# Audio tower block: the FFN's token rows gathered by TensorE matmuls instead of GpSimd's indirect DMAs, with all steps unrolled and the FFN one step later

## The chip, the cores and the metric

One core of a Trainium2 chip runs the whole program. The metric is the device time of one execution in microseconds; the time of a version is the median of its runs.

## What is computed

The input is x, 32 batches of 375 tokens of 128 features, fp32. Three parts follow one another:

```
h = relu(concat(x[t], x[t+1], x[t+2]) @ W_tok.T + b_tok)          # 373 tokens
n = layernorm(h)
scores = (n @ W_qk @ n.T) / sqrt(128) + 0.5 * (j - i), causal
h = h + softmax(scores) @ (n @ W_v.T + b_v)
n2 = layernorm(h)
aff = softmax(n2 @ W_gate)                       # 16 experts
gating, index = top_k(aff.T, 46)                 # 46 tokens for each expert of each batch
x_in = n2[index]                                 # the gather
x_e = gelu(x_in @ w1[e] + b1[e]) @ w2[e] + b2[e]
out = h;  out[index] += gating * x_e             # the scatter
```

## The kernel before

The five engines and the DMA queue each run one list of instructions in order and wait for one another by semaphores. All are written as *steps* j = 0 to 45. A step works on several batches at once, each a stage further: the input and projection of batch j (`x`), attention scores of batch j-1 (`a`), softmax times values of batch j-2 (`c`), router of batch j-3 (`r`). After every eight batches (a *group*) one step transposes the affinities (`t`), two steps run top-k on VectorE (`top_first`, `top_last`: nine operations each, over 373 columns), one builds tables of indices and gates (`tables`). From step 14 on, each step also does one *pair* of experts for one group (`f` = j-14, 32 pairs in all: 4 groups x 8 pairs). A pair has two halves, a and b, of one expert each, with 8 x 46 = 368 token slots, in three tiles of 128, 128 and 112 rows. Steps 14 to 34 so hold both attention work and a pair ("mixed steps"), steps 35 to 45 only a pair (the tail). Long runs of equal steps are hardware loops (`Fori` in `steps`).

Around the change, for each half:

- SP stores the normalised rows xn2 of each batch into HBM (`store_rows`, L320 to L324), beside the rows of h that go to the output.
- VectorE copies the half's row numbers (`next_indices`, L827); GpSimd fetches the rows with three indirect DMAs (`gather`, L416) one step ahead, from HBM into xg; TensorE transposes them (`gather_transpose`, L539) into a PSUM bank; ScalarE copies them to xgT with a factor 0.5 (`copy_gathered`, L705).
- TensorE multiplies by w1 (`ffn1`, L546); ScalarE adds the bias (L713), squares (L719); VectorE forms the argument of tanh (`gelu_argument`, L882), ScalarE takes tanh (L724), VectorE forms the hidden rows (`hidden`, L890); TensorE multiplies by w2 (`ffn2`, L559); ScalarE applies the gates (`weigh`, L684, tiles y_a and y_b).
- GpSimd adds the rows into the output with three indirect DMAs (`scatter`, L432). Since both halves and all pairs add into the same rows, each scatter waits until the one before it has landed: the a half of pair f for `scattered[1]` of pair f-1, the b half of f for `scattered[0]` of f. VectorE writes the gates and scatter indices (`scatter_table`, L874 and L876), and waits for the scatter of the same half of the pair before.

GpSimd's order in a step is: gather a for the next pair, scatter b of the last pair, gather b, scatter a of this pair. In TensorE's step the transposes of gathered a rows stand ahead of the attention probabilities' transposes, and those of b ahead of the product with the values (PV, L618). After that come q (L626), the transposes of x (L480), the scores (L528), v (L640), ffn2 of a, the projection (L492) and ffn2 of b. VectorE's step begins with the copy of hres (L942), takes the maximum of the logits (L957), subtracts it (L965), does the statistics of h (L810), adds attention to h (L986), and ends with the normalisation (L918).

## Time and profile before

| | |
|---|---|
| Median of 3 runs | 799.39 us (799.25 to 800.19) |
| Span of the profiled execution | 798.7 us |
| TensorE matmuls busy | 540.6 us (68%) |
| VectorE busy | 408.5 us (51%) |
| ScalarE busy | 341.6 us (43%) |
| GpSimd busy | 528.7 us (66%) |
| HBM read and written | 27.15 and 24.47 MB |

The profile is of one execution. Busy times are of instructions of that engine; an indirect DMA on GpSimd counts as busy while GpSimd prepares it, and not while the data move. The granted clock is TensorE's: 1.00 is 2.4 GHz, 0.50 is 1.2 GHz. A time from one row's start to the next row's start is what an instruction costs its queue; the durations of neighbours overlap a little.

### The profile page before, as it was taken

The numbers are of one execution on the slowest core, as the hardware profiler recorded it, in microseconds if no ns is written. First come the engines' busy times: TensorE is split into PE (matmuls) and PEld (weight loads), VectorE is DVE, ScalarE is ACT, GpSimd is POOL, SyncE is SP. The second block draws the span as 40 slices with busy tenths as digits, with TensorE's granted clock in tenths as the row PEclk, the third lists the DMA queues.
The fourth block names the chain that finished last, engine by engine and source line by source line (L and its number), as shares of the span: only waits on it lengthen the run. The fifth ranks groups of instructions, "written<-read, shape, count | busy, mean of one in ns | idle before, by whom it ended". The sixth has DMA issues, their size and how long they took to land.

```text
span 798.7 us, 12745 instructions
## 1 busy us (share of the span) xinstructions
PE 540.6 (68%) x3197; PEld 431.6 (54%) x3197; DVE 408.5 (51%) x1957; ACT 341.6 (43%) x932; POOL 528.7 (66%) x403
## 2 busy tenths in 40 slices
PE   4499999799776978887778787754545444444430
PEld 4377777689665867676667676543333222222220
DVE  5777778977555875555568565543431111111110
ACT  1244454457555555555546555443222222322220
POOL 8400000048888888888888888888888888888864
PEclk9699999999898888888889898886555555555555
DMA  1012212135444444444444444444333333333332
GB/s 47 11 40 58 58 50 56 44 95 101 90 89 85 83 88 83 81 80 83 80 83 82 85 88 72 75 72 73 55 57 54 51 51 51 55 53 51 51 33 21
DMA packets 91616, 52.19 MB, mean 65 GB/s; under 512 B 12153, under 2 KB 88495, under 8 KB 91567
## 3 DMA queue, kind: packets, MB, share of 16 engines
q0 software_dynamic: 32768, 24.14, 22.8%
q1 hardware_dynamic: 58802, 27.52, 12.5%
q8 instruction: 18, 0.29, 0.2%
q14 instruction: 28, 0.23, 0.1%
HBM read 27.15 MB, written 24.47 MB: 65 GB/s over the span
## 4 chain that ended last, share of the span: by engine, by line
POOL 40%; issue 27%; DVE 12%; PE 10%; DMA 9%; POOLq 1%; ACT 1%; DVEq 0%; SPq 0%; ACTq 0%
POOL out L432 27%; POOL xg_a L416 7%; POOL xg_b L416 6%; DMA out<-y_a,scatter_idx 5%; DMA out<-y_b,scatter_idx 4%; PE bank L618 3%; DVE xn L918 2%; PE bank L492 1%; DVE h L986 1%; PE bank L582 1%; DVE stats L810 1%; PE bank L517 1%; DVE sq L904 1%; PE bank L528 1%; DVE probs L932 1%
## 5 line engine op out<-in xcount | busy, mean ns | idle before, releaser
L416 POOL DMA_INDIRECT xg_a<-xn_rows,gather_idx x96 | 101.0, 1053 | 166.8 <-DMA xn_rows<-xn 133.8
L432 POOL DMA_INDIRECT out<-y_a,scatter_idx x96 | 154.4, 1608 | 31.8 <-issue 26.4
L432 POOL DMA_INDIRECT out<-y_b,scatter_idx x96 | 150.7, 1570 | 34.1 <-issue 31.5
L471 PE MATMUL bank<-bias_rows,ones_bf 96*128 96x128 bf16 (+3 forms) x384 | 91.3, 238 | 42.2 <-ACT y_a L684 18.6
L416 POOL DMA_INDIRECT xg_b<-xn_rows,gather_idx x96 | 95.9, 999 | 29.3 <-issue 29.3
L874 DVE COPY gate<-tab_gate 128x3 f32<-128x3 f32 (+1 forms) x64 | 12.2, 191 | 197.5 <-DMA out<-y_b,scatter_idx 184.8
L539 PE MATMUL bank<-ident,xg_b 128*128 128x128 f32 (+1 forms) x96 | 26.5, 411 | 90.5 <-DMA xg_b<-xn_rows,gather_idx 90.5
L492 PE MATMUL bank<-w_tokT,xT 128*128 128x128 f32 x576 | 80.1, 288 | 0.0
L539 PEld LDWEIGHTS bank<-ident,xg_b 128*128 128x128 f32 (+1 forms) x96 | 16.2, 206 | 117.6 <-DMA xg_b<-xn_rows,gather_idx 114.3
L471 PEld LDWEIGHTS bank<-bias_rows,ones_bf 96*128 96x128 bf16 (+1 forms) x384 | 43.8, 114 | 66.2 <-issue 33.2
L492 PEld LDWEIGHTS bank<-w_tokT,xT 128*128 128x128 f32 x576 | 73.8, 196 | 1.2
L618 PE MATMUL bank<-v,probsT 128*128 128x128 f32 x384 | 68.2, 346 | 4.1 <-DVE r_exp L965 3.7
L618 PEld LDWEIGHTS bank<-v,probsT 128*128 128x128 f32 x384 | 64.9, 260 | 6.7 <-issue 3.9
L684 ACT ACTIVATE y_b<-bank,gate 128x128 f32<-128x128 f32 (+1 forms) x96 | 28.3, 370 | 71.0 <-DVE scatter_idx L876 71.0
L605 PE MATMUL bank<-ident,xn 128*128 128x128 f32 x96 | 21.3, 341 | 54.7 <-DVE xn L918 45.4
L918 DVE TENSOR_SCALAR xn<-h,mv,rstd 128x128 f32<-128x128 f32 x192 | 55.5, 363 | 1.6 <-DVE rstd L911 0.4
L731 ACT ACTIVATE probs<-probs,neg_max 128x128 f32<-128x128 f32 (+2 forms) x96 | 47.7, 502 | 9.2 <-DVE neg_max L1030 8.8
L986 DVE SCALAR_TENSOR_TENSOR h<-bank,row_inv,hres 128x128 f32<-128x128 f32 x96 | 27.7, 344 | 46.7 <-PE bank L618 46.5
L528 PE MATMUL bank<-xnT,qT 128*128 128x128 f32 (+2 forms) x192 | 49.0, 392 | 3.6 <-ACT qT L763 3.6
L810 DVE BATCH_NORM_STATS2 stats<-h 128x6 f32<-128x128 f32 x192 | 43.3, 281 | 9.3 <-ACT h L749 7.3
L559 PE MATMUL bank<-w_b,hidT_b 128*128 128x128 f32 (+1 forms) x192 | 46.6, 368 | 0.0
L559 PE MATMUL bank<-w_a,hidT_a 128*128 128x128 f32 (+1 forms) x192 | 45.8, 362 | 0.0
(123 smaller groups left out, 1216.4 us busy)
## 6 DMA issues: line engine op xcount, KB each, us to landing
xs<-in_x SPq DMA_DIRECT2D x32, 128.0 KB
out<-h SPq DMA_DIRECT2D x32, 128.0 KB
xn_rows<-xn SPq DMA_DIRECT2D x32, 128.0 KB
w_a<-in_L_ffn_w SPq DMA_DIRECT2D x64, 64.0 KB
w_b<-in_L_ffn_w SPq DMA_DIRECT2D x64, 64.0 KB
xs<-in_x SPq DMA_DIRECT2D x32, 59.5 KB
out<-h SPq DMA_DIRECT2D x32, 58.5 KB
xn_rows<-xn SPq DMA_DIRECT2D x32, 58.5 KB
```

Of the source, the lines that this page charges most:

```text
L416: pool.indirect_dma_start(out=xg[half][0:n, tt, :], out_offset=None, in_=xn2_rows[g], in_offset=bass.IndirectOffsetOnAxis(ap=gather_idx[0: ...
L432: pool.indirect_dma_start(out=out_rows, out_offset=bass.IndirectOffsetOnAxis(ap=scatter_idx[0:n, half, tt:tt + 1], axis=0), in_=y[half][0: ...
L471: return mm(out_ap, ones_bf[:, 0:out_ap.shape[0]], bias_rows[:, col], start=start, stop=False)
L492: last = mm(tile, xT[:, tt * P + k:tt * P + k + P], w_tokT[:, k * D:(k + 1) * D], start=False, stop=(k == CTX - 1))
L528: last = mm(ps_s[i][:, off:off + SW[tt]], qT[:, tt * P:(tt + 1) * P], xnT[:, 0:SW[tt]], start=True, stop=True)
L539: last = tr(ps_f[half][:, tt * P:tt * P + n], xg[half][0:n, tt, :], ident[0:n, 0:n])
L559: last = mm(tile, hidT[half][:, tt * P:tt * P + n], w2_sb[half][:, :], start=False, stop=True)
L618: last = mm(ps_v[:, tt * P:(tt + 1) * P], probsT[:, SO[tt] // P + k, :], v[:, k, :], start=(k == 0), stop=(k == tt))
L731: A(tile, tile, ACT.Exp, bias=neg_max[:, tt:tt + 1], accum_out=row_sum[:, tt:tt + 1]).then_inc(exp_done, 1)
L810: last = V.bn_stats(stats[:, side, tt, :], src[:, tt, :])
L918: last = V.tensor_scalar(dst[:, tt, :], src[:, tt, :], mv[:, k, 0:1], rstd[:, k:k + 1], ALU.subtract, ALU.mult)
L986: last = V.scalar_tensor_tensor(h2[:, tt, :], ps_v[:, tt * P:(tt + 1) * P], row_inv[:, tt:tt + 1], hres[:, tt, :], ALU.mult, ALU.add)
```

## The change

GpSimd's gathers are gone, and xn2 is no longer stored to HBM. VectorE's normalised rows of the last three groups are kept in SBUF (`xn2` grows to 3 groups x 8 batches x 3 tiles). In their place:

- SP loads the token numbers that top-k chose, for four experts and four batches at a time (a *half*, 4 x 4 x 46 = 736 numbers), the same to all 128 partitions (`load_chosen`, 368 KB into SBUF).
- VectorE compares these 736 numbers with the number of each partition's row, once for each of the three tiles of tokens; the result `pick` is 1 where the row is chosen, else 0 (`make_pick`, L834).
- TensorE multiplies the kept rows (as weights) with `pick`, 184 columns at a time, three tiles summed, four batches of a half: 12 matmuls a step, in two banks of 6 (`gather`, L528). What comes out is already transposed. ScalarE copies it (`copy_picked`, L705). Two steps fill the rows for four experts, that is for two pairs.
- The pair is done one step later (`f` = j-15), the steps run to j = 46, and the halves' work (`half` = j-13) begins with step 13.
- In the steps: `ffn1` of a moves to the front of TensorE's step, bias and square of a to the front of ScalarE's; `ffn1` of b stands ahead of PV; gelu's argument and the hidden rows of a come a place earlier on VectorE; ScalarE copies x (`copy_x`) after the second tanh instead of before it. All loops are unrolled.

```diff
-            def gather(f, half, g):
-                pool.wait_ge(gather_idx_ready[half], f + 1)
-                if not first(f):
-                    pool.wait_ge(xg_transposed, f * 2 - 1 + half)
-                alone(pool)
-                for tt in range(TILES):
-                    n = ROWS[tt]
-                    pool.indirect_dma_start(
-                        out=xg[half][0:n, tt, :], out_offset=None, in_=xn2_rows[g],
-                        in_offset=bass.IndirectOffsetOnAxis(ap=gather_idx[0:n, half, tt:tt + 1], axis=0)) \
-                        .then_inc(gathered[half], 16)
...
-                if at.prepares:
-                    gather(0 if at.f is None else at.f + 1, 0, at.next_group)
-                if at.f is not None and not first(at.f):
-                    scatter(at.f - 1, 1)
-                if at.prepares:
-                    gather(0 if at.f is None else at.f + 1, 1, at.next_group)
                 if at.f is not None:
+                    if not first(at.f):
+                        scatter(at.f - 1, 1)
                     scatter(at.f, 0)
...
+            def load_chosen(n):
+
+                if n >= 2:
+                    sp.wait_ge(pick_ready, n - 1)
+                q, half = n // 2 % (E // QUAD), n % 2
+                rows = slots_dram[2].rearrange("(e g) s -> e g s", g=G)
+                sp.dma_start(chosen[n % 2].rearrange("p e g s -> p e (g s)"),
+                             rows[q * QUAD:(q + 1) * QUAD, half * G // 2:(half + 1) * G // 2, :]
+                             .rearrange("e g s -> e (g s)").partition_broadcast(P)).then_inc(chosen_loaded[n % 2], 16)
...
+                def make_pick():
...
+                    dve.wait_ge(chosen_loaded[n % 2], n // 2 * 16 + 16)
+                    if n >= 2:
+                        dve.wait_ge(picked, n * 2 - 2)
+                    for tt in range(TILES):
+                        last = V.tensor_scalar(pick[n % 2][:, tt, :, :, :].rearrange("p e g s -> p (e g s)"),
+                                               chosen[n % 2].rearrange("p e g s -> p (e g s)"),
+                                               token_of_row[:, tt:tt + 1], None, ALU.is_equal)
+                    last.then_inc(pick_ready, 1)
...
+                def gather(bank):
+
+                    n = at.half
+                    pe.wait_ge(pick_ready, n + 1)
+                    if f is not None:
+                        pe.wait_ge(u_copied, f * 2 + bank + 1)
...
+                    for i in range(2):
+                        g = half * G // 2 + bank * 2 + i
+                        for tt in range(TILES):
+                            last = mm(ps_f[bank][:, i * QUAD * CAP:(i + 1) * QUAD * CAP]
+                                      .rearrange("p (e s) -> p e s", e=QUAD),
+                                      xn2[:, group % XN2_GROUPS, g, tt, :], pick[n % 2][:, tt, :, bank * 2 + i, :],
+                                      start=(tt == 0), stop=(tt == TILES - 1), is_transpose=GATHER_AS_TRANSPOSE)
+                    last.then_inc(picked, 1)
```

How the instructions stand now. On TensorE, the first part of a mixed step before (from the transposes of xn2 to q):

```order
L569 MATMUL bank<-ident,xn 128x128 x3
L539 MATMUL bank<-ident,xg_a 128x128 x2
L539 MATMUL bank<-ident,xg_a 128x112
L517 MATMUL bank<-ident,probs 128x128 x6
L582 MATMUL bank<-w_gate_sb,xn2T 128x16 x3
L605 MATMUL bank<-ident,xn 128x128 x3
L546 MATMUL bank<-xgT_a,w_a 128x368
L539 MATMUL bank<-ident,xg_b 128x128 x2
L539 MATMUL bank<-ident,xg_b 128x112
L618 MATMUL bank<-v,probsT 128x128 x6
L626 MATMUL bank<-xnT,w_qk_sb 128x384
L546 MATMUL bank<-xgT_b,w_b 128x368
```

The same part of the changed kernel (the lines L564, L501, L577, L600, L614 and L622 are L569, L517, L582, L605, L618 and L626 of before):

```order
L564 MATMUL bank<-ident,xn 128x128 x3
L540 MATMUL bank<-xgT,w_a 128x368
L501 MATMUL bank<-ident,probs 128x128 x6
L577 MATMUL bank<-w_gate_sb,xn2T 128x16 x3
L600 MATMUL bank<-ident,xn 128x128 x3
L528 MATMUL bank<-pick,xn 128x184 x6
L540 MATMUL bank<-xgT,w_b 128x368
L614 MATMUL bank<-v,probsT 128x128 x6
L622 MATMUL bank<-xnT,w_qk_sb 128x384
L528 MATMUL bank<-pick,xn 128x184 x6
```

Both gathers' transposes are gone; six gather matmuls stand between the transposes of xn and PV, and six between q and the transposes of x.

On VectorE, the start of a mixed step before (hres to the attention sum, then gelu's argument of a):

```order
L942 COPY hres<-hnext 128x384
L947 RECIPROCAL row_inv<-row_sum 128x3
L952 COPY hnext<-h 128x384
L957 TENSOR_REDUCE r_max<-bank 128x3
L961 TENSOR_SCALAR half_b<-b1T 128x2
L965 TENSOR_TENSOR r_exp<-bank,r_max 128x48
L827 COPY gather_idx<-tab_idx 128x3 x2
L810 BN_STATS stats<-h 128x6 x3
L815 BN_AGGR mv<-stats 128x2 x3
L986 SCALAR_TENSOR_TENSOR h<-bank,row_inv,hres 128x128 x3
L882 SCALAR_TENSOR_TENSOR gelu_in_a<-u_sq_a,u_a 128x368
```

The same place in a step of the changed kernel that also builds tables (L846, L847):

```order
L953 COPY hres<-hnext 128x384
L958 RECIPROCAL row_inv<-row_sum 128x3
L963 COPY hnext<-h 128x384
L968 TENSOR_REDUCE r_max<-bank 128x3
L972 TENSOR_SCALAR half_b<-b1T 128x2
L976 TENSOR_TENSOR r_exp<-bank,r_max 128x48
L846 CAST tab_idx<-bank 128x48
L847 COPY tab_gate<-bank 128x48
L834 TENSOR_SCALAR pick<-chosen,token_of_row 128x736 x3
L812 BN_STATS stats<-h 128x6 x3
L817 BN_AGGR mv<-stats 128x2 x3
L893 SCALAR_TENSOR_TENSOR gelu_in_a<-u_sq_a,u_a 128x368
```

The compares took the place of the two index copies, behind the logits' reduction and subtraction.

## Rows read from the trace of the kernel before

**Rows 1.** The page, part 4: the chain that ended last, by engine.

```profile
POOL 40%; issue 27%; DVE 12%; PE 10%; DMA 9%; POOLq 1%; ACT 1%; DVEq 0%; SPq 0%; ACTq 0%
```

**Rows 2.** Windows: length, each engine's busy us, granted clock, DMA share, GB/s.

```profile
180.00:200.00 20.00, 19.36 (x160) 17.83 (x158) 14.52 (x78) 14.96 (x44) 16.00 (x13) 1.00 0.52 101
...
280.00:400.00 120.00, 95.45 (x613) 82.83 (x614) 69.25 (x361) 64.97 (x181) 97.44 (x75) 0.85 0.46 83
...
580.00:680.00 100.00, 47.49 (x149) 28.36 (x149) 20.26 (x72) 28.86 (x71) 81.41 (x62) 0.50 0.35 53
```

**Rows 3.** Timeline, GpSimd, mixed steps: start us, length us, engine, line, operation.

```profile
299.47 1.62 POOL L432 DMA_INDIRECT out<-y_a,scatter_idx  x1 [0.30 <-issue]
...
305.12 1.03 POOL L416 DMA_INDIRECT xg_a<-xn_rows,gather_idx  x1 [0.30 <-issue]
...
309.28 1.62 POOL L432 DMA_INDIRECT out<-y_b,scatter_idx  x1 [0.30 <-issue]
...
318.77 1.62 POOL L432 DMA_INDIRECT out<-y_a,scatter_idx  x1 [0.30 <-DVE gather_idx L827]
```

**Rows 4.** Timeline, the end: the first instruction of each of the last three scatters.

```profile
772.55 1.56 POOL L432 DMA_INDIRECT out<-y_b,scatter_idx  x1 [2.58 <-DMA out<-y_a,scatter_idx]
...
780.36 1.56 POOL L432 DMA_INDIRECT out<-y_a,scatter_idx  x1 [2.60 <-DMA out<-y_b,scatter_idx]
...
788.46 1.56 POOL L432 DMA_INDIRECT out<-y_b,scatter_idx  x1 [2.89 <-issue]
```

**Rows 5.** Timeline, TensorE, one mixed step without a pause; the last row begins the next.

```profile
184.56 0.49 PE L569 MATMUL bank<-ident,xn 128*128 128x128 f32 x3
...
186.81 0.78 PE L546 MATMUL bank<-xgT_a,w_a 128*128 128x368 f32 x2
187.43 0.48 PE L539 MATMUL bank<-ident,xg_b 128*128 128x128 f32 x3
187.75 1.51 PE L618 MATMUL bank<-v,probsT 128*128 128x128 f32 x12
189.10 0.81 PE L626 MATMUL bank<-xnT,w_qk_sb 128*128 128x384 f32 x2
189.75 0.78 PE L546 MATMUL bank<-xgT_b,w_b 128*128 128x368 f32 x2
...
197.32 0.49 PE L569 MATMUL bank<-ident,xn 128*128 128x128 f32 x3
```

**Rows 6.** VectorE and ScalarE in that step; then single lines: minimum, median, maximum ns.

```profile
186.88 0.21 DVE L965 TENSOR_TENSOR r_exp<-bank,r_max 128x48 f32<-128x48 f32 x1
...
194.19 0.88 ACT L684 ACTIVATE y_a<-bank,gate 128x128 f32<-128x128 f32 x3
...
L942 DVE COPY hres<-hnext x32: 343/351/354, 39.3 to 529.0; 128x384 f32<-128x384 f32 x32
...
L882 DVE SCALAR_TENSOR_TENSOR gelu_in_a<-u_sq_a,u_a x32: 527/532/554, 177.3 to 768.1; 128x368 f32<-128x368 f32 x32
...
L874 DVE COPY gate<-tab_gate x64: 157/169/406, 180.1 to 779.7; 128x3 f32<-128x3 f32 x38, 128x3 f32 x26
...
L918 DVE TENSOR_SCALAR xn<-h,mv,rstd x192: 327/342/667, 29.7 to 541.4; 128x128 f32<-128x128 f32 x192
```

**Rows 7.** Timeline: starts of steps; plain (113, 123), top-k (135, 148), steps 13, 14.

```profile
113.09 0.55 PE L569 MATMUL bank<-ident,xn 128*128 128x128 f32 x3 [0.25 <-DVE xn L918]
...
123.73 0.55 PE L569 MATMUL bank<-ident,xn 128*128 128x128 f32 x3 [0.17 <-DVE xn L918]
...
135.26 0.35 DVE L942 COPY hres<-hnext 128x384 f32<-128x384 f32 x1
...
148.04 0.35 DVE L942 COPY hres<-hnext 128x384 f32<-128x384 f32 x1
...
159.60 0.55 PE L569 MATMUL bank<-ident,xn 128*128 128x128 f32 x3 [1.35 <-DVE xn L918]
...
171.74 0.55 PE L569 MATMUL bank<-ident,xn 128*128 128x128 f32 x3
```

More of the change, by code:

```diff
@@ L377, in _ @@
                     .then_inc(b2_loaded, 16)
-            steps(sp, step)
+            steps(step)
             sp.wait_ge(scattered[1], NF * 48)
@@ L606, in step @@
                     last.then_inc(xn_transposed, 1)
+                if at.half is not None:
+                    gather(0)
                 if f is not None:
-                    ffn1(0)
-                    gather_transpose(1)
+                    ffn1(1)
                 if c is not None:
@@ L626, in step @@
                     mm(ps_q[:, 0:SP], w_qk_sb[:, :], xnT[:, :], start=True, stop=True).then_inc(q_done, 1)
-                if f is not None:
-                    ffn1(1)
+                if at.half is not None:
+                    gather(1)
                 if at.next_x is not None:
@@ L660, in step @@
                     last.then_inc(aff_transposed, 1)
-            steps(pe, step)
+            steps(step)
         @block.scalar
@@ L756, in step @@
                 if f is not None:
-                    copy_gathered(1)
-                    bias(0)
-                    square(0)
+                    tanh(0)
+                if at.half is not None:
+                    copy_picked(0)
+                if f is not None:
+                    bias(1)
+                    square(1)
                 if a is not None:
@@ L763, in step @@
                     A(qT[:, :], ps_q[:, 0:SP], ACT.Copy, scale=SCALE).then_inc(q_copied, 1)
-                if f is not None:
-                    tanh(0)
-                    bias(1)
                 if r is not None:
@@ L771, in step @@
                 if f is not None:
-                    square(1)
+                    tanh(1)
+                if at.half is not None:
+                    copy_picked(1)
                 if at.next_x is not None:
                     copy_x(at.next_x)
-                if f is not None:
-                    tanh(1)
                 if a is not None:
@@ L782, in step @@
                     weigh(f, 0)
-            steps(act, step)
+            steps(step)
             weigh(NF - 1, 1)
@@ L969, in step @@
                     make_tables(at.tables)
-                if at.prepares:
-                    next_indices(0)
-                    next_indices(1)
+                if at.half is not None:
+                    make_pick()
                 if x is not None:
@@ L977, in step @@
                 top_k(4)
+                if f is not None:
+                    gelu_argument(0)
                 if c is not None:
@@ L996, in step @@
                 top_k(6)
-                if f is not None:
-                    hidden(0)
                 top_k(7)
@@ L1086 @@
     out = nc.dram_tensor("out_0", (batch, rows, d), f32, kind="ExternalOutput").ap()
-    group = 128 // experts
-    xn2_rows = [nc.dram_tensor(f"xn2_rows_{i}", (group * rows, d), f32).ap() for i in range(batch // group)]
-    slots_dram = nc.dram_tensor("slots_scratch", (2, 128, rows // experts * 2), f32).ap()
-    audio_tower_block(nc, *args, out, xn2_rows, slots_dram)
+    slots_dram = nc.dram_tensor("slots_scratch", (3, 128, rows // experts * 2), f32).ap()
+    audio_tower_block(nc, *args, out, slots_dram)
     r = _run(nc, [arrays], core_ids=[0])
```

199 lines of the change are left out of this document (99 added, 100 removed).

## The prediction, made before the changed kernel ran

> **What bounds the kernel now.** I read the page first. TensorE is busy for 68% of the span and GpSimd for 66%, yet in the chain that ended last GpSimd's instructions hold 40% and "issue" another 27%, and TensorE 10% [rows 1]. So I looked at the stages [rows 2]. Up to 160 us no pair of experts is in work. From 280 to 400 GpSimd is busy for 97.4 of 120 us, TensorE for 95.5 at a granted clock of 0.85. From 580 on only the FFN is left, TensorE stands at clock 0.50, and GpSimd is busy for 81.4 of 100 us. The queue of GpSimd in the mixed stretch shows why [rows 3]: a scatter of three instructions, a gather of three, a scatter, a gather, with no hole but the 0.30 us between any two. From one scatter of y_a to the next are 318.77 - 299.47 = 19.3 us, and that is one pair. 32 pairs of 19.3 us are 618 us of the 798.7.
>
> What comes next if GpSimd's issue gets shorter stands in two other places. At the end no gathers are left, and each scatter waits for the one before it to land (the code's wait, since both add into the same rows): from first instruction to first instruction they stand 780.36 - 772.55 = 7.81 and 788.46 - 780.36 = 8.10 us apart [rows 4]. **A pair of scatters can't come faster than 15.9 us**, gathers or none. And at 184 us, before the scatters had filled the queue, TensorE ran a whole step with an FFN pair back to back at full clock, in 197.32 - 184.56 = 12.76 us [rows 5].
>
> **The change, part by part.**
>
> GpSimd. Six gathers a pair go, 64 groups in all: in rows 3 a group costs 309.28 - 305.12 = 4.16 us of the queue. Were the queue the only limit, a pair would fall from 19.3 to about 11 us. But the wait for landing then shows: 15.9.
>
> TensorE, a step with a pair. Removed are two transposes of gathered rows, 187.75 - 187.43 = 0.32 us each [rows 5]: -0.64. Added are 12 fp32 matmuls of 184 columns. In rows 5 six matmuls of 128 columns take 189.10 - 187.75 = 1.35 us, 0.225 each, and one of 384 takes 189.75 - 189.10 = 0.65; on the line between them one of 184 is 0.32. 12 x 0.32 = 3.8. The queue's work is 12.76 - 0.64 + 3.82 = 15.9 us, just the scatters' own pace.
>
> VectorE. Added are three compares of 736 elements a step. None is in the trace, so I bound them. A copy of 384 fp32 elements in SBUF takes 0.35 us, one of 3 takes 0.17, so 736 would take 0.53 at that rate; a two-input operation of 368 takes 0.53, and at its rate 736 would take 0.91 [rows 6]. I take the copy, being the nearest in form (one tensor in, SBUF to SBUF): three back to back 1.5 us, at the other rate 2.6. Two index copies go (0.3).
>
> Where they stand is worse than what they cost. They come behind the reduction of the logits, and the first half of the gather on TensorE, which now stands ahead of PV, waits for them. In rows 6 r_exp is taken from 186.88; 0.12 later the compares could begin, end at 188.5 and release TensorE at about 188.65. TensorE has by then transposed xn (it started the next matmul at 186.81 [rows 5]). So it stands for 1.85 us in every step, and behind it in its queue PV, q, scores and all the rest. The second half of the gather finds its matrix ready and covers ScalarE's copy of q. **A mixed step: 15.9 + 1.85 = 17.8 us**, 1.5 less than 19.3. Its FFN operations on ScalarE are only moved: copy_x now stands behind tanh of the second half, and by my count gets there as the projection needs it. VectorE's own work, with waits, was within the 12.76 us and has room. The load of the chosen indices (368 KB, on SP's queue behind the w1 loads) is asked for more than half a step ahead of its use; the stores of xn2 (186 KB a step) go. I put both at nothing; their cover is that half step, some 9 us.
>
> Top-k steps. Two steps of eight carry nine more VectorE operations each. Without FFN such a step takes 148.04 - 135.26 = 12.78 us against 10.6 for a plain one (123.73 - 113.09) [rows 7]. Until now they hid under GpSimd's 19.3. Four such operations stand ahead of the compares: two hide behind the wait for the logits, two push them by some 0.9 us, and one behind the first bias add pushes gelu, tanh and copy_x by about 0.7. 19.4 us, for four steps.
>
> FFN one step later. Steps 13 and 14 get the gather, and the pair starts with step 15. Step 13 began at 159.60, step 14 at 171.74 [rows 7]. Step 13 grows by its wait for the chosen indices and the gather (1.9 + 1.9, part of it hidden) from 12.1 to about 17.5; step 14 from 10.6 to 15.5, the compares and the first half ahead of PV (3.3) and the second half ahead of the scores (1.5). Step 15 starts at 192.6 us; today the first pair started at 171.7.
>
> **The sum**, in the time of the profiled execution:
> - step 15 starts at 192.6;
> - steps 15 to 30 are 12 x 17.8 + 4 x 19.4 = 291.2: step 31 starts at 483.8;
> - y_a of a step was ready 195.07 - 184.56 = 10.5 us after TensorE began the step [rows 5, 6]; with 5.0 us more in TensorE's queue ahead of it, less 0.3 for the missing transposes of x, and 0.3 for GpSimd's start, the scatter of pair 16 begins at 483.8 + 15.5 = 499.3;
> - step 31 has no projection (nine matmuls of 128 columns, 2.0 us by rows 5), which takes TensorE under the scatters' pace, and from then on the scatters' chain is the bound: 31 more scatters at 7.955, 246.6 us, so the last begins at 745.9;
> - from its first instruction to the end of the span today are 798.7 - 788.46 = 10.2 us [rows 4]: span 756.1.
>
> The median of the runs shown, 799.39, is 0.7 above the profiled span of 798.7, so **757 us**.
>
> **A rule weighed.** In the mixed stretch GpSimd is busy for 97.4 of 120 us [rows 2], yet the 32 copies of hres on VectorE take between 343 and 354 ns, not one longer; a normalisation reaches 667 ns where the median is 342 [rows 6]. The Trainium skill (SBUF — State Buffer, "Who interferes with whom") says that a VectorE copy or tensor_scalar in its two-port mode and a GpSimd instruction exclude each other from a shared pair of ports, the later one standing for the whole of the other. By that rule the compares and the scatters would hold each other up: the copies don't bear it out as a full block, the longest normalisation fits it in part.
>
> **The rivals.**
> - *VectorE's compares hold GpSimd's scatters back, or run at the slower rate.* For: in the steps bound by the scatters (31 to 44 of those with compares) they come right as a scatter starts; if GpSimd stands for all of their 1.5 us, 14 steps add 21 us. At the slower rate the 18 steps with mixed work grow by 1.1 us, 20 us. Against: the copies above. Time 770 to 785. The full block is what the rule of the Trainium skill on the shared ports (SBUF — State Buffer, "Who interferes with whom") would make of it.
> - *No stall: the step runs at 15.9 us*, if the compares get ahead (VectorE early) or TensorE's columns are cheaper than the line. 16 steps less 1.85, and the top-k steps less part of theirs: about 35 us less, 722. Against: the order puts the logits ahead of the compares in the same step; nothing lets them run early.
> - *TensorE drops to its lower clock in the mixed steps* (1.2 instead of 2.4 GHz, granted 0.85 on average today with gaps of several us). Its queue would take 16 x 0.15 = 2.4 us more, 40 in all, 795. Against: with 90% of the step busy it looks like the stretch from 180 to 200, where 1.00 was granted [rows 2]. A tenth of it lies in my range.
> - *Slower than before.* Each of the three compares stands behind a whole scatter instruction of 1.6 us, and TensorE stands behind them: up to 4.8 us a step. A step of more than 17.8 + (799.4 - 757) / 18 = 20.2 us makes the kernel slower than before, so from 2.4 us of such blocking, and with all of it 840. Against it speak the steady copies in rows 6, beside a GpSimd that was busy four fifths of the time. The late start of the FFN (21 us) is what makes it possible at all.
>
> **How the numbers follow.** The forecast (mixed steps of 17 to 18.5 us set by TensorE, then the scatters' chain, whose landing may take 0.2 us more with loads beside it than in rows 4: 743 to 769) 0.52; the rival of 770 to 785 0.2; no stall 0.1; lower clock and other small stalls, 785 to 797, 0.07; slower 0.08; within 0.2%, which is about what a measurement of this kernel can tell from no change, 0.03. Faster 0.89. The range from 728 to 785 leaves out most of the no-stall case and the three last, about 0.2.
>
> **What would show it.** In the profile after: scatters in the last 240 us stand 7.8 to 8.2 us apart, with GpSimd waiting some 2.6 us before each; TensorE idles 1.5 to 2 us before the first gather matmul of each mixed step, released by the compares; the granted clock is 0.95 or more from 200 to 480; a compare takes 0.53 us (0.9 would be the rival); the 12 gather matmuls take 3.8 us; the first scatter starts at about 208. The forecast is wrong if mixed steps stand more than 19 us apart, or if scatter instructions run beyond 1.7 us in the tail.

## The result: 779.26 us, faster, but by less than half of what was forecast

| | before | forecast | measured |
|---|---|---|---|
| median, us | 799.39 | 757.0 (728 to 785) | 779.26 (775.82 to 779.95, 5 runs) |
| ratio to before | | 0.947 | 0.974, 95% interval 0.972 to 0.976 |
| span of the profiled execution, us | 798.7 | 756.1 | 774.0 |

The kernel is faster, by 20 us. Forecast were 42. The profiled execution is the quickest of the five, 775.82 us. They are spread over 4 us, those of the kernel before over 1.

The chain that ended last (the profile after, part 4) has changed its holder. GpSimd had 40% and "issue" 27% of it [rows 1]. Now:

```profile
PE 49%; DVE 16%; DMA 12%; POOL 12%; issue 8%; ACT 2%; POOLq 0%; SPq 0%; DVEq 0%; ACTq 0%
```

Four rows of GpSimd's timeline cut the span into the parts of the forecast: the first scatter of the kernel, that of pair 16 (first half), and the last two.

```profile
206.61 1.79 POOL L420 DMA_INDIRECT out<-y_a,scatter_idx  x1 [176.86 <-ACT y_a L680]
...
517.19 1.60 POOL L420 DMA_INDIRECT out<-y_a,scatter_idx  x1 [4.28 <-ACT y_a L680]
...
755.32 1.55 POOL L420 DMA_INDIRECT out<-y_a,scatter_idx  x1 [2.56 <-DMA out<-y_b,scatter_idx]
...
762.97 1.55 POOL L420 DMA_INDIRECT out<-y_b,scatter_idx  x1 [2.46 <-DMA out<-y_a,scatter_idx]
```

The first one starts at 206.6 (about 208 was forecast), and from the second to the last there are 762.97 - 517.19 = 245.8 us (forecast 246.6), with a wait of about 2.5 us for the landing before each (2.58 to 2.89 at the end of the kernel before [rows 4]). Only the piece between is wrong: the scatter of pair 16 came at 517.2, not 499.3. **The 17.9 us that the span is over the forecast all lie in the mixed steps.** The windows of steps 15 to 30 and of these 31 scatters (columns as in [rows 2]: length, busy us and instructions of each engine, granted clock, DMA share, GB/s):

```profile
188.35:501.12 312.77, 279.71 (x1884) 252.26 (x1885) 212.40 (x986) 166.18 (x463) 142.09 (x91) 0.93 0.39 72
517.19:762.97 245.78, 145.67 (x736) 121.26 (x734) 85.87 (x285) 91.25 (x231) 144.37 (x93) 0.80 0.39 61
```

Steps 15 to 30 take 312.8 us, not 291.2. Two of them, one behind the other, show what happens. Windows from the first transpose of one step to that of the next:

```profile
382.14:399.96 17.82, 16.11 (x119) 14.55 (x118) 12.06 (x59) 10.29 (x29) 9.34 (x7) 1.00 0.45 79
399.96:419.79 19.83, 18.13 (x123) 16.32 (x122) 12.11 (x58) 10.51 (x29) 9.55 (x7) 0.91 0.40 72
```

The first is 17.82 us long; the forecast had 17.8. The second is 2.0 us longer, at a granted clock of 0.91. It has three more matmuls at its end, the transposes of the affinities, which take 0.33 us; the other 1.7 us are not due to more work. TensorE's timeline in both (start, length, engine, line, operation, count, and the idle time before it with what ended it):

```profile
384.33 0.53 PE L600 MATMUL bank<-ident,xn 128*128 128x128 f32 x3
386.56 2.14 PE L528 MATMUL bank<-pick,xn 128*128 128x184 f32 x12 [1.71 <-DVE pick L834]
388.54 0.78 PE L540 MATMUL bank<-xgT,w_b 128*128 128x368 f32 x2
389.15 1.50 PE L614 MATMUL bank<-v,probsT 128*128 128x128 f32 x12
...
391.14 2.03 PE L528 MATMUL bank<-pick,xn 128*128 128x184 f32 x12
393.01 0.48 PE L464 MATMUL bank<-ident,xs 128*128 128x128 f32 x3
...
402.15 0.53 PE L600 MATMUL bank<-ident,xn 128*128 128x128 f32 x3
404.38 3.33 PE L528 MATMUL bank<-pick,xn 128*128 128x184 f32 x12 [1.70 <-DVE pick L834]
407.50 1.32 PE L540 MATMUL bank<-xgT,w_b 128*128 128x368 f32 x2
408.66 1.50 PE L614 MATMUL bank<-v,probsT 128*128 128x128 f32 x12
...
419.46 0.48 PE L654 MATMUL bank<-ident,aff 128*128 128x128 f32 x3
```

TensorE transposes xn and stands for 1.7 us until VectorE has made `pick`. In the first step it goes on at full speed: six gather matmuls (12 records) in 2.14 us, 0.78 for the next two. In the second the same two groups take 3.33 and 1.32 (from start to start 1.69 us more: 4.28 instead of 2.59), and then PV is back at 1.50, its length at full clock. So between 404.38 and 408.66 TensorE was for part of the time at the lower of its two levels, 1.2 GHz instead of 2.4. Over the 16 steps 15 to 30, windows like these two show a granted clock of 0.85 to 0.92 in 11 of them and 1.00 in five. In the twelve ordinary steps the waits do not tell the two kinds apart: 1.1 to 1.9 us where the clock stays, 1.1 to 2.1 where it falls. The four top-k steps, with 2.6 us of wait, are all among the 11. What decides between two steps with the same wait stays open.

VectorE's side of that wait, in the first of the two steps, and then the compare over the whole kernel (minimum, median and maximum in ns):

```profile
384.76 0.21 DVE L976 TENSOR_TENSOR r_exp<-bank,r_max 128x48 f32<-128x48 f32 x1
384.89 1.62 DVE L834 TENSOR_SCALAR pick<-chosen,token_of_row 128x736 f32<-128x736 f32 x3
```

```profile
L834 DVE TENSOR_SCALAR pick<-chosen,token_of_row x96: 582/596/917, 159.2 to 709.0; 128x736 f32<-128x736 f32 x96
```

The compares stand where the forecast put them, right behind r_exp, and take 0.60 us each.

### The profile page after: what moved, and what is told of

Same layout as the page of the kernel before. It is cut to its first block, busy times and chain, and to the rows that moved or that the text cites. A ratio compares the mean times of both kernels' runs of the same rounds, so it can differ in the third digit from the quotient of the medians.

```text
span 774.0 us, 12332 instructions
## 1 busy us (share of the span) xinstructions
PE 592.4 (77%) x3773; PEld 515.8 (67%) x3773; DVE 453.3 (59%) x1994; ACT 343.5 (44%) x932; POOL 325.7 (42%) x212
## 4 chain that ended last, share of the span: by engine, by line
PE 49%; DVE 16%; DMA 12%; POOL 12%; issue 8%; ACT 2%; POOLq 0%; SPq 0%; DVEq 0%; ACTq 0%
PE bank L528 12%; POOL out L420 12%; PE bank L476 8%; DMA out<-y_a,scatter_idx 6%; PE bank L614 6%; DMA out<-y_b,scatter_idx 5%; PE bank L512 5%; DVE pick L834 4%; PE bank L553 3%; PE bank L540 3%; PE bank L636 3%; PE bank L622 2%; PE bank L501 2%; PE bank L577 2%; PE bank L455 2%
## 5 line engine op out<-in xcount | busy, mean ns | idle before, releaser
L528 PE MATMUL bank<-pick,xn 128*128 128x184 f32 x768 | 171.6, 385 | 90.0 <-DVE pick L834 81.7
L528 PEld LDWEIGHTS bank<-pick,xn 128*128 128x128 f32 x768 | 154.3, 233 | 114.8 <-DVE pick L834 92.1
L455 PE MATMUL bank<-bias_rows,ones_bf 96*128 96x128 bf16 (+1 forms) x384 | 86.2, 224 | 40.4 <-ACT y_a L680 23.6
L714 ACT ACTIVATE u_a<-bank,half_b 128x368 f32<-128x368 f32 x32 | 18.1, 567 | 90.2 <-issue 51.5
L614 PEld LDWEIGHTS bank<-v,probsT 128*128 128x128 f32 x384 | 49.0, 198 | 12.3 <-DVE r_exp L976 5.6
L705 ACT ACTIVATE xgT<-bank 128x368 f32<-128x368 f32 x64 | 30.1, 470 | 59.9 <-PE bank L528 59.9
L834 DVE TENSOR_SCALAR pick<-chosen,token_of_row 128x736 f32<-128x736 f32 x96 | 55.0, 628 | 0.3 <-DMA chosen<-slots_scratch 0.2
L812 DVE BATCH_NORM_STATS2 stats<-h 128x6 f32<-128x128 f32 x192 | 43.3, 281 | 19.7 <-ACT h L751 18.2
L614 PE MATMUL bank<-v,probsT 128*128 128x128 f32 x384 | 50.3, 282 | 3.6 <-DVE r_exp L976 3.2
L943 DVE CUSTOM_DVE_ANT_0 probs<-bank,dist_bias 128x128 f32<-128x128 f32 (+2 forms) x96 | 40.6, 423 | 19.0 <-PE bank L512 18.5
L725 ACT ACTIVATE tanh_out_b<-gelu_in_b 128x368 f32<-128x368 f32 x32 | 16.3, 510 | 71.8 <-DVE gelu_in_b L893 71.8
L893 DVE SCALAR_TENSOR_TENSOR gelu_in_b<-u_sq_b,u_b 128x368 f32<-128x368 f32 x32 | 17.2, 538 | 44.0 <-ACT u_sq_b L720 44.0
```

The source lines that it names most:

```text
L455: return mm(out_ap, ones_bf[:, 0:out_ap.shape[0]], bias_rows[:, col], start=start, stop=False)
L528: last = mm(ps_f[bank][:, i * QUAD * CAP:(i + 1) * QUAD * CAP] .rearrange("p (e s) -> p e s", e=QUAD), xn2[:, group % XN2_GROUPS, g, tt, : ...
L614: last = mm(ps_v[:, tt * P:(tt + 1) * P], probsT[:, SO[tt] // P + k, :], v[:, k, :], start=(k == 0), stop=(k == tt))
L705: A(xgT[n // 2 % 2][:, g:g + 2, :, :].rearrange("p g e s -> p (g e s)"), ps_f[bank][:, 0:2 * QUAD * CAP], ACT.Copy, scale=0.5).then_inc(xg ...
L812: last = V.bn_stats(stats[:, side, tt, :], src[:, tt, :])
L834: last = V.tensor_scalar(pick[n % 2][:, tt, :, :, :].rearrange("p e g s -> p (e g s)"), chosen[n % 2].rearrange("p e g s -> p (e g s)"), t ...
```

## The experiments

The theory after this reading: (1) the mixed step is the forecast's, and what is missing is the clock after TensorE's wait for the compares; (2) at the end the scatters' chain is the bound. Rivals: the compares also cost through GpSimd's ports; the delay of the FFN or the unrolling changed something else; it is the load of the step, not the wait, that sets the clock.

**e2: useless work in the wait.** Six fp32 matmuls with the identity into columns that nobody reads, between the transposes of xn and the gather, in each of the 20 steps that have both. They stand ahead of the signal for which ScalarE's copy of xnT waits, so that copy comes later too. Nothing else is changed; the kernel does strictly more.

```diff
                     for tt in range(TILES):
                         last = tr(ps_q[:, tt * P:(tt + 1) * P], xn[:, tt, :], ident[:, :])
+                    if at.half is not None:
+                        for _ in range(6):
+                            last = mm(ps_q[:, SP:SP + P], ident[:, :], ident[:, :], start=True, stop=True)
                     last.then_inc(xn_transposed, 1)
```

> Six matmuls without use (128x128, fp32, the identity by itself, into spare columns) stand behind the transposes of xn in each step with a gather and attention work, so that TensorE works for 1.35 of the 1.7 us that it waits for the compares; the compares stay where they are. Theory (the missing part of the prediction is the lower clock that follows the wait): the first six gather matmuls take 2.1 us in each ordinary step and never 3.3, all ordinary mixed steps take 17.8 to 18.0 us, the granted clock from 200 to 480 rises from 0.94 to 0.99, and the span falls from 774 to 756, the predicted number. Rival (the gather after the wait is slow since VectorE has just written its operand, or for traffic): 3.3 us stay, and the span stays at 774 or grows.

Measured: 755.35 us (753.77 to 756.01), ratio 0.9445 (0.9426 to 0.9464): 24 us less than the changed kernel, by adding 120 useless matmuls. A row of its timeline of TensorE, and its line of granted clocks in 40 slices, in tenths (part 2 of the page):

```profile
356.13 2.14 PE L528 MATMUL bank<-pick,xn 128*128 128x184 f32 x12 [0.36 <-DVE pick L837]
```

```profile
PEclk9699999899999999999999999999987887888655
```

The wait is down to 0.36 us in most steps (0.6 in two ordinary steps, 1.27 in the top-k steps), and the gather takes at most 2.14 in each of the 16 steps. Ordinary steps are 17.82 to 18.2 us, the top-k steps 19.2 to 19.4 (forecast 19.4), and steps 15 to 30 take 293.0 us where the forecast said 291.2. This window of e2 covers steps 15 to 30:

```profile
187.36:480.40 293.04, 281.12 (x2076) 256.36 (x2077) 212.33 (x986) 163.85 (x463) 142.60 (x91) 1.00 0.43 77
```

**e10: the same work behind the wait.** The control. If the share of busy time kept the clock up, the place of the matmuls would not matter. There are six in each of 21 steps, 126 in all, one step more than in e2.

```diff
                     pe.wait_ge(pT_copied, c * 2 + 2)
+                    if at.half is not None:
+                        for _ in range(6):
+                            mm(ps_v[:, 0:P], probsT[:, 0, :], v[:, 0, :], start=True, stop=True)
                     for tt in range(TILES):
```

> The changed kernel, with the same amount of useless work as in e2_fill (six fp32 matmuls of 128 columns in each step with a pair, 1.5 us there), but behind the first half of the gather, ahead of PV, where TensorE does not wait: the control for e2_fill. Theory (what matters is that e2_fill's matmuls stand in TensorE's wait for the compares): the wait stays 1.7 us, the clock is at its low level after it in about every second mixed step as before, first gather matmuls of 3.3 us included, and each of the 16 mixed steps is 1.3 to 1.5 us longer: 779.3 + 21 to 24 = 800 to 803. Rival (it is the share of the step in which TensorE has work that keeps the clock, wherever the work stands): all ordinary mixed steps at a granted clock of 1.00 and 17.8 + 1.4 = 19.2 us, so nearly the time of the changed kernel, 776 to 782.

Measured: 802.69 us (796.07 to 807.76, 10 runs), ratio 1.003 (1.000 to 1.006). As the theory expected, and 47 us behind e2 with the same work in each mixed step. TensorE's timeline:

```profile
385.25 3.40 PE L528 MATMUL bank<-pick,xn 128*128 128x184 f32 x12 [1.71 <-DVE pick L837]
388.44 1.25 PE L540 MATMUL bank<-xgT,w_b 128*128 128x368 f32 x2
389.52 1.50 PE L614 MATMUL bank<-v,probsT 128*128 128x128 f32 x12
390.86 1.50 PE L617 MATMUL bank<-v,probsT 128*128 128x128 f32 x12
```

The added work (L614) costs its 1.3 us a step, the wait is 1.71 as before, and the slow gather behind it comes in 10 of the 16 steps.

**e3: the compares twice.** It doubles the suspected wait. A second set of three compares into a tile that nobody reads stands ahead of the real ones.

```diff
+                    for tt in range(TILES):
+                        V.tensor_scalar(unused[:, tt, :], ..., token_of_row[:, tt:tt + 1], None, ALU.is_equal)
                     for tt in range(TILES):
                         last = V.tensor_scalar(pick[n % 2]...
```

> Each step makes its three compares twice, the first time into a tile that nobody reads, so that TensorE waits longer by 1.65 us. Theory (wait plus clock): every mixed step now pays for the lower clock, so a mixed step takes 17.8 + 1.65 + 1.7 = 21.2 us, the 16 of them 2.2 us more than now on average, and the two steps before the first pair 1.7 each: 774 + 38 = 812. If the clock had no part: 18 x 1.65 = 30 more, 804. If the wait were not on the path that sets the step: below 780.

Measured: 833.3 us (831.99 to 833.97), ratio 1.043 (1.041 to 1.045). The direction was right, the size was not: the profiled span is 830.2 us, 56 more than the 774.0 of the changed kernel, where 38 were expected.

```profile
374.20 3.82 PE L529 MATMUL bank<-pick,xn 128*128 128x184 f32 x12 [3.24 <-DVE pick L838]
```

With a wait of 3.24 us in the ordinary steps (2.6 behind the top-k steps, 4.15 in them) the clock was low (0.84 to 0.92) in every mixed step, and these were 20.8 to 23.8 us long. Steps 15 to 30 take 352.5 us instead of 312.8, 39.7 more, where 35 were expected. Steps 31 to 33 became 19.5 to 20.7 us long, over the scatters' pace, so that they too counted; I had left those out. From step 31 to the end are 12.3 us more than in the changed kernel.

**e1: the compares ahead of the logits' maximum.** It was expected to leave no wait.

```diff
                 top_k(1)
+                if at.half is not None:
+                    make_pick()
                 if r is not None:
...
-                if at.half is not None:
-                    make_pick()
```

> The three compares are moved ahead of the logits' maximum on VectorE, into the 1.7 us in which VectorE waits for the logits; nothing else changes. Theory (the mixed steps of the changed kernel are long because TensorE stands 1.7 us for the compares, and because its clock then often falls for some 3.4 us): the wait goes, the clock stays at 1.00, a mixed step falls from 19.0 on average to 16.0 or 16.2, top-k steps to 17.5, and the scatters' chain of 15.9 becomes the bound: 16 steps x 3 us, the span falls from 774 to about 727. Rival (the steps are long for the gather matmuls themselves): only the 1.7 us go and slow gathers of 3.3 us remain, 747. Second rival (something else is late next): no change, 770 to 779.

Measured: 762.75 us (759.86 to 767.5), ratio 0.956 (0.952 to 0.961). Faster, but its span of 758.5 is far from 727. The wait did not go, it changed its owner. TensorE's timeline of an ordinary step, and a row of the waits between 188 and 486 us (waiter, line, what it waited for, us in all, times, longest):

```profile
342.81 2.11 PE L528 MATMUL bank<-pick,xn 128*128 128x184 f32 x12 [0.78 <-ACT u_a L714]
```

```profile
ACT u_a L714 <- DVE half_b L974: 38.3, 16, 3.9
```

The gather now waits 0.78 us for ScalarE's u_a, which reads the bank that the gather is to write, and u_a waits for `half_b`, the halved bias, which VectorE makes only behind the logits' maximum. The ordinary steps from 16 to 30, with waits of 1.2 us at most, ran at clock 1.00 (17.15 us, most of them); the top-k steps, with 2.2 to 2.9 us of wait, at 0.85 to 0.92 (20.5 to 22.6 us).

**e7: the bias moved as well.**

```diff
+                if f is not None:
+
+                    V.tensor_scalar(half_b1[:, :], b1T[:, bass.ds(pair(f)[1], 2)], 0.5, None, ALU.mult) \
+                        .then_inc(pair_ready, 1)
                 if c is not None:
 
                     dve.wait_ge(h_kept, c + 1)
...
+                if at.half is not None:
+                    make_pick()
...
                 if r is not None:
```

Both are taken out of their old places.

> The changed kernel, with VectorE's three compares ahead of the logits' maximum (as in e1_pick_early) and also the halved bias of the FFN (half_b) first in the step, since in e1_pick_early TensorE no longer waited for the compares but for ScalarE's u_a, which waits for half_b. Theory (a wait of TensorE of more than about 0.8 us in a mixed step is what costs the clock, so with no wait none is lost): TensorE waits less than 0.3 us before the first gather matmul, ordinary mixed steps are 17.15 - 0.78 = 16.4 us at a granted clock of 1.00, top-k steps 17.5 to 18.5; steps 15 to 30 take 12 x 16.4 + 4 x 18 = 269 us instead of 296.8 in e1_pick_early, and the time is 762.75 - 28 = 735 (728 to 740), below e2_fill's 755.35. Rival (in the top-k steps the clock falls for another reason, such as TensorE's later waits in these steps): ordinary steps 16.4, top-k steps 20 to 22 as in e1_pick_early, about 745 to 752. Second rival (u_a is bound by another input and the wait stays): 760.

Measured: 742.96 us (741.61 to 745.85), ratio 0.930 (0.927 to 0.933). Most of the gain came; 8 us did not. The wait for u_a ahead of the first half is gone, but the ordinary steps average 17.2 us, not 16.4, and VectorE shows a wait that was not there before. Its timeline, and the row for it in the waits between 188 and 470 us:

```profile
328.63 0.17 DVE L884 COPY gate<-tab_gate 128x3 f32<-128x3 f32 x1 [1.30 <-DMA out<-y_b,scatter_idx]
...
330.48 1.61 DVE L834 TENSOR_SCALAR pick<-chosen,token_of_row 128x736 f32<-128x736 f32 x3
```

```profile
DVE gate L884 <- DMA out<-y_b,scatter_idx: 8.9, 7, 1.6
```

With steps of some 16 us, the scatter of the last pair has not landed when VectorE wants to overwrite its gate and indices, and xn and the compares are queued behind that copy.

**e11: gate and indices twice, by the parity of the pair.**

```diff
-        scatter_idx = sb("scatter_idx", [P, 2, TILES], I32)
-        gate = sb("gate", [P, 2, TILES])
+        scatter_idx = sb("scatter_idx", [P, 4, TILES], I32)
+        gate = sb("gate", [P, 4, TILES])
...
-                    if not first(f):
-                        dve.wait_ge(scattered[half], f * 48)
-                        dve.wait_ge(y_ready, f * 2 - 1 + half)
+                    if f > 1:
+                        dve.wait_ge(scattered[half], f * 48 - 48)
+                        dve.wait_ge(y_ready, f * 2 - 3 + half)
```

> e7_both_early (742.96 us, not the 735 expected) with the gate and index tables of the scatters kept twice, by the parity of the pair. In e7_both_early's trace a new wait stands ahead of the compares: VectorE's copy of the gate of the second half waits for the scatter of the pair before to land, 8.9 us in 7 of the steps 15 to 30, and the normalisation of xn, half_b and the compares stand behind it. Theory (that wait is what makes the ordinary steps 17.2 instead of 16.4 us): it is gone, TensorE's wait before the gather shrinks, and with it most of the low clock; steps 15 to 30 take 281.0 - 8.9 to 14 us, the tail is as before: 729 to 734 us. Rival (the scatters' own pace of 15.9 us for a pair is already the limit, and the wait only moves to ScalarE's y or to GpSimd): 739 to 743.

Measured: 734.64 us (733.55 to 737.77), ratio 0.918 (0.916 to 0.920), the best of the versions that compute everything, and just above the 729 to 734 that was expected. Seven of the twelve ordinary steps now take 15.85 to 16.05 us. TensorE's timeline in one of them:

```profile
360.18 0.53 PE L600 MATMUL bank<-ident,xn 128*128 128x128 f32 x3
360.54 2.04 PE L528 MATMUL bank<-pick,xn 128*128 128x184 f32 x12
```

No wait at all. This is the 15.9 us that the forecast had as TensorE's queue and as the scatters' pace. The clock is low in two of the 16 steps, each the one behind a pair of top-k steps, where TensorE stood for about 3 us ahead of its transposes.

**e8: e7 and the useless matmuls of e2 together.**

> e7_both_early (742.96 us) with the six useless matmuls of e2_fill ahead of the gather. There five of the 16 mixed steps have no wait ahead of the gather, the others 0.2 to 1.5 us, and three are at a low clock (0.91 to 0.92, 20.55, 19.28 and 19.68 us). Theory: the 1.5 us of useless work cost what the wait doesn't hide, about 16 x 1.5 - 9.9 (the sum of the waits) = 14 us, and give back some 1.7 us in each of the three: 743 + 14 - 5 = 752 (747 to 756), so filling does not pay once the wait is short. Rival (the clock of those three steps costs more than their length shows, or the steps are held by something else than TensorE's queue): 735 to 743, a better version still.

Measured: 749.51 us (748.5 to 750.99), ratio 0.938 (0.936 to 0.940), 6.6 us slower than e7 and inside the expected range. The clock is at 1.00 in all 16 mixed steps, but each now holds 1.3 us more of work. Filling pays only while there is a long wait to fill.

**e4 and e5: the unrolling and the delay by themselves**, both on the kernel before, with its gathers. e4 turns the planner's list of loop starts into all steps:

```diff
-            starts = (0, 1, 2, 3, 10, 11, 12, 13, 14, 15, 16, 18, 19, 20, 21, 22, 26, 27, 28, 29, 30, 31, 32, 33, 34,
-                      35, 36, 37, 38, last, last + 1)
+            starts = tuple(range(last + 2))
```

> The kernel before with its step loops unrolled and nothing else. The theory gives the unrolling no part: 798.5 to 799.5, within 0.2% of before. Rival: loops cost or save some tenths of a microsecond a step; 0.3 us in each of 46 steps would show as 785.

e5 adds to that the pair one step later:

```diff
-                    f=j - 14 if lo >= 14 else None,
-                    f_group=(lo - 14) // PAIRS,
...
+                    f=j - 15 if lo >= 15 else None,
+                    f_group=(lo - 15) // PAIRS,
...
```

> The kernel before with its loops unrolled (the edit of e4_before_unrolled, 794.85 us) and the pair of experts one step later, still with GpSimd's gathers. It prices the delay by itself. By the prediction's terms the kernel loses one step without a pair before the first FFN: a plain step was 10.6 us long and a full one 12.8, and nothing is won in return, as GpSimd's queue is full from the first pair on; so 794.9 + 10.6 to 12.8 = 805 to 808. Rival: the pair one step later finds its rows or weights ready sooner and the pace of 19.3 us for a pair falls, so that part of the delay comes back: 795 to 803.

Measured: e4 794.85 us, ratio 0.994 (0.992 to 0.996); e5 805.92 us, ratio 1.0075 (1.005 to 1.010). So the unrolling gives 4.5 us, which I had put at nothing, and the delay costs 11.1, inside the 10.6 to 12.8 that was expected. GpSimd's first scatter, of e4 and then of e5:

```profile
179.16 1.62 POOL L431 DMA_INDIRECT out<-y_a,scatter_idx  x1 [0.59 <-issue]
```

```profile
190.10 1.62 POOL L431 DMA_INDIRECT out<-y_a,scatter_idx  x1 [0.59 <-issue]
```

In the kernel before it began at 183.21. Most of what the unrolling gives is there before the first scatter. It comes from steps 3 to 9, one hardware loop in the kernel before. TensorE's start of step 3 in the kernel before, and its starts of steps 3 and 10 in e4:

```profile
48.80 0.54 PE L569 MATMUL bank<-ident,xn 128*128 128x128 f32 x3
```

```profile
48.78 0.54 PE L568 MATMUL bank<-ident,xn 128*128 128x128 f32 x3
...
119.80 0.53 PE L568 MATMUL bank<-ident,xn 128*128 128x128 f32 x3
```

In the kernel before step 10 began at 123.73 [rows 7]. So these seven steps take 71.0 us unrolled and 74.9 in the loop, 0.56 us less each. What in a loop costs this time is not shown. The difference of 10.9 us between the first scatters of e4 and e5 is the delay, and it stays to the end.

The three parts of the change then are: unrolling -4.5, delay +11.1, and for the gather on TensorE, with the new order of instructions and the stores of xn2 that went, what is left, 779.3 - 805.9 = -26.7 us. No run takes these last apart.

**e9: two targets for the scatters**, on e7. The second halves go to another tensor, and no half waits for the other, only for its own scatter of the pair before.

```diff
-                if half:
-                    pool.wait_ge(scattered[0], f * 48 + 48)
-                elif not first(f):
-                    pool.wait_ge(scattered[1], f * 48)
+                if not first(f):
+                    pool.wait_ge(scattered[half], f * 48)
...
-                        out=out_rows,
+                        out=(out_rows, second)[half],
```

> e7_both_early, with the scatters of the second half going to another tensor, so that each half waits only for its own last scatter and never for the other half's; the output lacks the second half's part. It tells whether the wait for the landing sets the last 240 us. Theory of the prediction (the scatters' chain, 7.93 us for each, is the bound there, GpSimd waiting 2.6 us before each): GpSimd needs 6 instructions of about 1.6 us and their gaps of 0.3 for a pair, 11 us, TensorE 9.3 us busy in 15.86; the pairs then come 11 to 12.5 us apart once the attention work is over (the last 10), and one or two us sooner in the five before: 40 to 50 us less than e7_both_early, and the mixed steps as there. Rival (TensorE at a low clock, or the queue of loads, is next behind at almost the same pace): pairs 14 to 15.5 us apart, 5 to 20 us less.

Measured: one execution of 682.81 us, span 681.0 against 741.2 for e7: 60 us less, more than the 40 to 50 expected. GpSimd's timeline near the end, the first instruction of three scatters of y_a:

```profile
630.76 1.55 POOL L418 DMA_INDIRECT out<-y_a,scatter_idx  x1 [2.35 <-ACT y_a L678]
...
642.12 1.55 POOL L418 DMA_INDIRECT out<-y_a,scatter_idx  x1 [0.31 <-issue]
...
653.25 1.55 POOL L418 DMA_INDIRECT out<-y_a,scatter_idx  x1 [0.31 <-issue]
```

The last four pairs come 11.1 to 11.4 us apart instead of about 15.6 in e7, with almost no hole in GpSimd's queue; those before, from 555 us on, are 12.6 apart on average, and before every second scatter of y_a GpSimd waits 2.35 to 3.7 us for ScalarE. The scatter of pair 16 begins at 473.94, in e7 at 485.02: 11 of the 60 us fall before it, in the mixed steps, where none was expected, and the other 49 in the stretch bound by the scatters. There the wait for the other half's landing is the bound. The version isn't usable as it is: its output lacks the second half of every pair, and a final addition of the two tensors would have to be paid.

## Why the forecast was wrong, step by step

- **Removed and added work: right.** The queue's work in a step was given as 15.9 us: the steps of e11 without a wait take 15.85. Twelve gather matmuls were put at 3.8; from start to start of what follows they are 388.54 - 386.56 = 1.98 and 393.01 - 391.14 = 1.87 in the step above, 3.85. A compare was put at 0.53 (0.91 at the other end): 0.60. The load of the chosen numbers was put at nothing: VectorE waits 0.2 us for it in the whole kernel.
- **The wait for the compares: right, in place and in size.** 1.85 us were given. The profile calls 1.71 us idle. From the start of the transposes of xn to the start of the gather are 386.56 - 384.33 = 2.23 us, and 360.54 - 360.18 = 0.36 in e11, where nothing is waited for, so the wait costs the queue 1.87. The ordinary step without any loss of clock is 17.82 us, the forecast's 17.8; the top-k steps are 19.2 to 19.4 (e2), the forecast's 19.4.
- **The clock in the mixed steps: this is the step that failed.** The sum has no term for it: a mixed step is 17.8 us at full clock. I had TensorE dropping to its lower level as a rival (16 x 0.15 = 2.4 us a step), and set it aside because "with 90% of the step busy it looks like the stretch from 180 to 200, where 1.00 was granted"; my range had room for a tenth of it. That stretch was busy at 97% (19.36 of 20 us [rows 2]) and had no wait of 1.7 us in it. The stall that I put into the step myself made it unlike the stretch I compared it with. Measured: against the same steps of e2, 11 of the 16 steps are 1.5 to 3.0 us longer, most of them 1.7. Steps 15 to 30 take 312.8 us in the changed kernel and 293.0 with the wait filled (e2), so the clock is 19.7 of the 21.6 us by which they missed, 1.2 us a step on average. The steps then are 19.5 us apart on average, beyond the 19 that the prediction itself named as the sign that it is wrong. e10 shows that filling elsewhere doesn't do it, e3 that a longer wait makes it every step.
- **The end: right in sum.** 245.8 us for 31 scatters against 246.6, and e9 shows that the wait for the landing is what sets most of them. The first pairs are not yet bound by it: there the scatters of y_a still wait for ScalarE's y_a, as in this row of GpSimd's timeline,

```profile
533.56 1.60 POOL L420 DMA_INDIRECT out<-y_a,scatter_idx  x1 [2.90 <-ACT y_a L680]
```

  and the pairs 16 to 18 begin 16.4 and 16.3 us apart. Later most are 15.5 to 15.9 apart, a little less than the 15.9 given. The two small misses cancel. From the last scatter to the end are 11.0 us, 10.2 were given.
- **Steps 13 and 14: right in sum, by luck.** They take 15.56 and 16.66 us, 32.2 in sum, where 17.5 and 15.5 were given. Step 13 was put 1.9 us too long. Step 14 has a loss of clock in it, which the forecast did not have; in e2 it takes 15.00 at full clock. Step 14 here, and in e2:

```profile
171.69:188.35 16.66, 14.92 (x98) 13.59 (x96) 9.77 (x48) 5.99 (x17) 0.00 (x0) 0.90 0.15 41
```

```profile
172.36:187.36 15.00, 14.60 (x110) 13.32 (x108) 9.78 (x48) 6.00 (x17) 0.00 (x0) 1.00 0.16 47
```

  Step 15 began at 188.35 instead of 192.6, mostly because step 13 began 3.5 us sooner. The loops' unrolling stands in the change and was not costed; e4 gives it 4.5 us, which hid part of the miss.
- **The span adds up:** -4.3 (start of step 15) + 21.6 (steps 15 to 30) + 0.6 (from step 31 to the scatter of pair 16) - 0.8 (31 scatters) + 0.8 (the end) = 17.9. The other 4.4 us of the 22.3 by which the median missed lie between the profiled span and the median: 5.3 us here, where I took over 0.7 from the kernel before (the rest is rounding). Of the 5.3 us 1.8 lie around the span of the same execution and 3.4 between that execution and the median. The timed runs of the kernels that lose the clock in some steps only are spread (4 us here, 8 in e1, 12 in e10 over ten runs), those of e2, where it stays, over 2. That fits a number of slow steps that differs from run to run, and so does that in e10 the two quickest runs (796.07 and 796.49 us) were granted 0.903 over the span and the slowest (807.76) 0.884; the slow steps themselves are counted in one execution only.
- **The rival of the blocked ports: not so here.** At the end the compares fall beside GpSimd's scatters. VectorE's and GpSimd's timelines there:

```profile
676.39 1.90 DVE L834 TENSOR_SCALAR pick<-chosen,token_of_row 128x736 f32<-128x736 f32 x3
```

```profile
676.88 1.55 POOL L420 DMA_INDIRECT out<-y_a,scatter_idx  x1 [2.66 <-DMA out<-y_b,scatter_idx]
678.74 1.55 POOL L420 DMA_INDIRECT out<-y_a,scatter_idx  x1 [0.30 <-issue]
```

Three compares take 1.90 us instead of 1.62, and the scatter instruction that starts in the midst of them takes its usual 1.55. So the price is 0.3 us for VectorE and nothing for GpSimd. The whole kernel agrees: the 32 sets of compares take 1.61 to 1.63 us away from scatter instructions and at most 2.00 beside them, and the 192 scatter instructions 1.56 us on average, 1.59 in the kernel before. Some run beyond 1.7 us, four of them from 590 us on, which the prediction named as a sign against it, but there were more of these in the kernel before, which had no compares. The Trainium skill (SBUF — State Buffer, "Who interferes with whom") has the later of two such instructions stand for the whole of the other when VectorE is in its two-port mode. The trace does not show that here: neither instruction stood for the other's length. Whether the compares use the shared ports at all was not tried.

- **The rival without a stall** was given 722 us and is not what happened. e1 shows that taking the compares forward does not make it: behind them stood the bias, behind that the tables' copy. With all three out of the way (e11) it is 734.6. The chances of what the range left out add up to more than the "about 0.2" written there: 0.07, 0.08 and 0.03 are 0.18, and most of this rival's 0.1 comes on top.

## What to carry over

When a change puts a new wait into an engine's queue, price it twice: its own length, and what TensorE's clock costs behind it. Compare the new step with a stretch of the trace that has such a wait, not with one that has the same work. And when a wait is taken away, look in the same order of instructions for the next one behind it: here there were three, the compares, the bias and the gate's copy, and the first two removals gave less than expected because of the one that came next.

## What was not expected of the hardware

- With a wait of mostly 1.7 us, once in a step of 17.8 us, TensorE was at its lower clock for a while in 11 of 16 steps. The steps of e2, e7 and e1 among the 16 whose longest wait was at most 1.27 us were all at full clock, and with waits of 3.24 us (e3) none was. In between both happened: two steps of e7 with waits of 1.47 and 1.49 us were at 0.92 and 0.91, a third with 1.48 at 1.00, and so was step 13 of the changed kernel with 1.52 and 1.45. Of the two mixed steps of the changed kernel with waits of 0.56 and 1.10 us close behind each other one was low and one was not. The loss in the changed kernel is about 1.7 us in most cases.
- Useless matmuls in that wait, six a step, made the kernel 24 us faster, and six a step behind it 23 us slower.
- Unrolled loops alone gave 4.5 us of 799, with the same work in every step; 3.9 of them came in the seven steps of one loop.
